# Gated linear attention: three levels of the pair products drained by ScalarE in blocks, and the levels of two tiles interleaved

## The edit

Levels 0, 1 and 2 are no longer kept by VectorE's predicated copy, but by ScalarE, which copies each of their blocks (1, 2 and 4 blocks, for all four heads at once) from PSUM into `weights`. For levels 0 and 1 TensorE also computes only these blocks. The levels of both tiles go through banks 6 and 7 in one interleaved order. ScalarE drains its levels of tile 0 ahead of the two Silu activations and those of tile 1 behind them; VectorE drains levels 3 to 7.

```diff
+    BLOCKED = 3
+    PAIR_ORDER = [(0, 0), (0, 1), (0, 2), (0, 3), (1, 0), (0, 4), (1, 1), (0, 5), (1, 2), (0, 6), (0, 7), (1, 3), (1, 4),
+                  (1, 5), (1, 6), (1, 7)]
+
+    def pair_bank(b, l):
+        return 6 + PAIR_ORDER.index((b, l)) % 2
+
+    def blocks(l):
+
+        m = P >> (l + 1)
+        return [(2 * m * n, 2 * m * n + m, m) for n in range(1 << l)]
...
-            def pair_products(i, b):
-                pe.wait_ge(s[b]["q_ready"], now(i))
-                pe.wait_ge(s[b]["k_ready"], 2 * (i + 2))
-                for l in range(LEVELS + 1):
-                    j = 6 + l % 2
+            def pair_products(i):
+                for b, l in PAIR_ORDER:
+                    j = pair_bank(b, l)
+                    if l == 0:
+                        pe.wait_ge(s[b]["q_ready"], now(i))
+                        pe.wait_ge(s[b]["k_ready"], 2 * (i + 2))
                     free(i, j, f"pair{b}_{l}")
                     for h in range(HEADS):
-                        last = mm(bank[j][:, h * P:(h + 1) * P], k[b][h][:, l, :], q[b][h // 2][:, l, :], True, True)
+                        if l < 2:
+                            for first, asking, m in blocks(l):
+                                last = mm(bank[j][first:first + m, h * P + asking:h * P + asking + m],
+                                          k[b][h][:, l, first:first + m], q[b][h // 2][:, l, asking:asking + m], True,
+                                          True)
+                        else:
+                            last = mm(bank[j][:, h * P:(h + 1) * P], k[b][h][:, l, :], q[b][h // 2][:, l, :], True, True)
                     last.then_inc(full[j], 1)
...
+            def keep_blocks(i, b):
+                for l in range(BLOCKED):
+                    j = pair_bank(b, l)
+                    act.wait_ge(full[j], use(i, j, f"pair{b}_{l}"))
+                    products = bank[j][:, :].rearrange("p (h t) -> p h t", t=P)
+                    for first, asking, m in blocks(l):
+                        last = nc.scalar.copy(weights[b][first:first + m, :, asking:asking + m],
+                                              products[first:first + m, :, asking:asking + m])
+                    last.then_inc(drained[j], 1)
...
+                keep_blocks(i, 0)
                 for b in range(NB):
                     act.wait_ge(drained[4], use(i, 4, f"g{b}"))
                     nc.scalar.activation(silu[b][:, :], silu[b][:, :], ACT.Silu).then_inc(s[b]["silu_ready"], 1)
+                keep_blocks(i, 1)
...
                 for b in range(NB):
-                    for l in range(LEVELS + 1):
-                        j = 6 + l % 2
-                        if l:
-                            dve.wait_ge(drained[6 + (l - 1) % 2], use(i, 6 + (l - 1) % 2, f"pair{b}_{l - 1}"))
+                    for l in range(BLOCKED, LEVELS + 1):
+                        j = pair_bank(b, l)
+                        done = {pair_bank(b, d): d for d in (range(BLOCKED) if l == BLOCKED else (l - 1,))}
+                        for d in done.values():
+                            dve.wait_ge(drained[pair_bank(b, d)], use(i, pair_bank(b, d), f"pair{b}_{d}"))
                         dve.wait_ge(full[j], use(i, j, f"pair{b}_{l}"))
                         dve.sem_inc(dve_gate, 1)
                         nc.vector.copy_predicated(weights[b][:, :, :],
```

More of the change, by code:

```diff
@@ L1724, in gla_stage @@
             5: ["qk0", "decay0", "qk1", "decay1", "kv1"],
-            6: [f"pair{b}_{l}" for b in range(NB) for l in range(0, LEVELS + 1, 2)],
-            7: [f"pair{b}_{l}" for b in range(NB) for l in range(1, LEVELS + 1, 2)]}
+            6: [f"pair{b}_{l}" for b, l in PAIR_ORDER[0::2]],
+            7: [f"pair{b}_{l}" for b, l in PAIR_ORDER[1::2]]}
     with ExitStack() as ctx:
@@ L1895, in outputs @@
                 pe.wait_ge(s[b]["state_ready"], now(i - 1))
-                pe.wait_ge(drained[7], use(i, 7, f"pair{b}_{LEVELS}"))
+                pe.wait_ge(drained[pair_bank(b, LEVELS)], use(i, pair_bank(b, LEVELS), f"pair{b}_{LEVELS}"))
                 pe.wait_ge(drained[3], use(i, 3, f"v{b}"))
@@ L1941, in tile @@
                 gate_sums(i, 1)
-                pair_products(i, 0)
-                pair_products(i, 1)
+                pair_products(i)
                 for b in range(NB):
```

## What the kernel has to compute

```python
h = h + _L1_attn_ref(_layernorm(h, axis=-1), Wq, Wk, Wv, Wg, gk_w1, gk_w2, gk_b2, g_norm_w, Wo)

def _L1_attn_ref(x, ...):          # x: (2, 1024, 256), 4 heads, DK = 64, DV = 128
    q = heads(x @ Wq, DK) * scale
    k = heads(x @ Wk, DK)
    v = heads(x @ Wv, DV)
    gk = heads(jax.nn.log_sigmoid(x @ gk_w1 @ gk_w2 + gk_b2) / GATE_NORM, DK)
    def step(S, inp):
        q_t, k_t, v_t, g_t = inp
        S = S * jnp.exp(g_t)[..., None] + k_t[..., None] * v_t[..., None, :]
        o_t = jnp.einsum('bhk,bhkv->bhv', q_t, S)
        return (S, o_t)
    o = _gla_scan(q, k, v, gk)     # the steps above, over 1024 positions
    g = (x @ Wg).reshape(B, L, N_HEADS, DV)
    rms = o * jax.lax.rsqrt(jnp.mean(o * o, axis=-1, keepdims=True) + EPS)
    return (rms * g_norm_w * (g * jax.nn.sigmoid(g))).reshape(B, L, VALUE_DIM) @ Wo
```

## Where the time went without the edit

| | |
|---|---|
| time, median of 3 runs | 4664.74 us (4657.66 to 4666.64) |
| profiled execution: time, span | 4659.61 us, 4657.9 us |
| busy TensorE, VectorE, ScalarE, GpSimd | 4229.8 us (91%), 3195.7 us (69%), 2601.8 us (56%), 2014.6 us (43%) |
| gated linear attention stage, from its first projection | 3841 to 4358 us of the span |
| in that stretch (517 us) busy TensorE, VectorE, ScalarE, GpSimd | 423.4, 333.3, 183.7, 161.5 us |

### One profiled run, no edit

The page is one execution under the profiler, slowest core; times in us unless marked ns, Lnnn a source line. Parts: engine busy times, 40 slices in busy tenths (PEclk is TensorE's granted clock), DMA queues, the critical chain, the costliest instruction groups (busy, mean ns, idle before and its releaser), DMA issues. The chain is left out here.

```text
span 4657.9 us, 94650 instructions
## 1 busy us (share of the span) xinstructions
PE 4229.8 (91%) x29548; PEld 2833.7 (61%) x29548; DVE 3195.7 (69%) x5647; ACT 2601.8 (56%) x7170; POOL 2014.6 (43%) x1670
## 2 busy tenths in 40 slices
PE   4689995999999999999999999999999968888586
PEld 2434432566666666666666666666666646566574
DVE  4555653777777777777777777777777746666645
ACT  1224442677767776767767776777677733333132
POOL 1001112555555555555555555555555513332344
PEclk8889997999999999999999999999999989898798
DMA  0000003111131112111121113111211124000165
GB/s 19 0 2 1 2 1 140 31 29 33 35 96 32 30 35 87 41 29 35 44 87 30 33 35 96 30 30 35 69 33 29 33 83 148 14 14 9 51 197 156
DMA packets 176605, 224.93 MB, mean 48 GB/s; under 512 B 39559, under 2 KB 153978, under 8 KB 174396
## 3 DMA queue, kind: packets, MB, share of 16 engines
q1 hardware_dynamic: 169596, 206.43, 15.2%
q0 software_dynamic: 6912, 17.31, 1.2%
HBM read 132.79 MB, written 54.54 MB: 40 GB/s over the span
## 5 line engine op out<-in xcount | busy, mean ns | idle before, releaser
L1657 POOL TENSOR_TENSOR lt_turn_s<-lt_raw,lt_rot_s 128x512 f32<-128x512 f32 x384 | 662.5, 1745 | 1041.9 <-DVE lt_ss L1497 1041.9
L1153 PE MATMUL lt_a<-lt_wqkv,lt_xsT 128*128 (+1 forms) x2304 | 1107.1, 604 | 2.6 <-ACT lt_xsT L1367 2.6
L1405 ACT ACTIVATE lt_sm<-lt_sm,lt_minus_max 128x128 f32<-128x128 f32 x1536 | 594.3, 396 | 1.1
L1153 PEld LDWEIGHTS lt_a<-lt_wqkv,lt_xsT 128*128 128x128 f32 x2304 | 401.7, 191 | 312.8 <-issue 297.5
L1662 POOL TENSOR_TENSOR lt_rn<-lt_ss,lt_minus_half 128x16 f32<-128x16 f32 x192 | 560.0, 2916 | 0.0
L1153 PE MATMUL lt_o<-lt_w,lt_yT 128*128 128x341 f32 x1536 | 476.7, 453 | 1.8 <-ACT lt_yT L1426 1.8
L1375 ACT ACTIVATE lt_raw<-lt_a 128x512 f32<-128x512 f32 x384 | 228.3, 595 | 437.8 <-PE lt_a L1153 435.0
L1495 DVE TENSOR_REDUCE lt_ss<-lt_turn_s 128x16 f32<-128x1024 f32 x192 | 233.3, 1215 | 290.4 <-issue 148.9
L1153 PEld LDWEIGHTS lt_o<-lt_w,lt_yT 128*128 128x128 f32 x1536 | 285.8, 191 | 161.4 <-issue 47.5
L1153 PE MATMUL lt_o<-lt_wo,lt_oT 128*128 128x256 f32 x1536 | 347.2, 379 | 0.0
L1505 DVE TENSOR_TENSOR lt_turn_c<-lt_raw,lt_rot_c 128x1024 f32<-128x1024 f32 x192 | 335.4, 1747 | 0.0
(11 more groups left out here) (289 smaller groups left out, 8559.1 us busy)
## 6 DMA issues: line engine op xcount, KB each, us to landing
lt_v_back<-lt_v SPq DMA_DIRECT2D x192, 256.0 KB, 2.9
lt_wqkv<-in_ffn_wqkv SPq DMA_DIRECT2D x6, 3072.0 KB, 11.5
lt_xs<-tower_rows SPq DMA_DIRECT2D x192, 64.0 KB, 1.8
lt_x<-tower_rows SPq DMA_DIRECT2D x96, 128.0 KB, 2.0
tower_rows<-lt_out_tile SPq DMA_DIRECT2D x96, 128.0 KB, 1.8
me_xg<-expert_rows SPq DMA_DIRECT2D x96, 128.0 KB
expert_results<-me_ys SPq DMA_DIRECT2D x96, 128.0 KB, 2.0
lt_w<-in_ffn_w SPq DMA_DIRECT2D x6, 1364.0 KB, 5.8
```

Source lines behind the costliest of these rows:

```text
L1153: return nc.tensor.matmul(out, lhsT, rhs, start=start, stop=stop)
L1405: last = nc.scalar.activation(tile, tile, ACT.Exp, bias=minus_max[b][:, r, e, i:i + 1], accum_out=total[:, r, e, i:i + 1])
L1657: last = nc.gpsimd.tensor_tensor(turn_s[:, half, :, first:first + H2], raw[b][:, half, :, other:other + H2], rot_s[:, half, first:first + ...
```

## Timing with the edit

The kernel needs nearly the same time, 0.47% less.

| | before | after |
|---|---|---|
| time, median of 5 runs each | 4662.5 us (4657.66 to 4666.64) | 4638.88 us (4636.12 to 4642.52) |
| ratio, 95% interval | | 0.9953 (0.9942 to 0.9963) |
| profiled execution: time, span | 4659.61, 4657.9 us | 4642.20, 4640.5 us |
| first projection of the stage to the end of its last output projection | 3841.7 to 4354.5 us, 512.8 us | 3844.5 to 4337.4 us, 492.8 us |

The kernel became 23.6 us faster by the medians. The profiled executions differ by 17.4 us: the stage is 20.0 us shorter and begins 2.8 us later, behind stages that the change does not touch; what follows it takes 303 us in both. The projections of the first pass also lie ahead of the first changed instruction, and they took 3.1 us longer.

What follows compares the result with a forecast made beforehand. TensorE, not VectorE, was taken to set the pair-product stretch; 3.1 us for three levels and about 0.3 us for small blocks make 3.4 us a pass, times 8: 27 us, so 4638 us, 8 times in 10 between 4622 and 4655.

Steps and rivals of the forecast that it cites:

- The step that TensorE and not VectorE sets this stretch: Pair products behind the idle time: two levels take 2.10 us, against 1.95 us of matmuls and 0.73 us of one drain.
- The price of 3.4 us a pass for levels done ahead and small blocks: Levels after 4003.4: 11 instead of 14, three at 1.05 us, 3.1 us, plus about 0.3 us from small blocks.
- The 0.3 us that the small blocks were to save: Level (1, 1), behind TensorE's idle time: its small blocks save about 0.3 us more a pass.
- The step that the slow clock stays: q and k still end at 4001.3, so TensorE still idles about 5 us; the granted clock of 0.50 stays.
- The step that what follows only moves forward: Outputs and normalization, behind the pair products, only move forward.
- The later Silu: Silu comes about 2 us later, GpSimd's gate product behind it; needed only after 4025, so no cost.
- The strongest way to the other side: Finer ScalarE-TensorE hand-offs keep clock 0.50: eight full levels cost about 0.85 us more each, 7 us a pass, about 4692 us; slower 0.06.
- an estimate of 1.0 us: ScalarE's four small copies of level 2 take 1.0 us, within the 2.10 us of a bank's turn.

## Review

### Why the prediction was right, and which of its steps were not

**Main cause of the outcome.** The kernel became 23.6 us faster (4662.5 to 4638.88 us, ratio 0.9953, 0.9942 to 0.9963) because ScalarE drains the first three levels of tile 0 while VectorE still scales q and k, so that TensorE does four levels ahead of its wait and not two, and has 11 levels left behind it and not 14. Call the pair stretch what lies between the last matmul ahead of the pair products and the last drain of a pass; the eight of them took 224.4 us before and 199.5 us after. With the interleaving left out and ScalarE draining tile 0 alone they took 200.7 us, and the kernel 4640.23 us, the gain of the whole change within the spread of the runs. With ScalarE draining tile 1 alone they took 215.6 us, and the kernel 4667.76 us, no gain. With unused matmuls added in TensorE's idle time of both kernels, one pair stretch took 26.19 us before and 22.98 us after in the passes whose granted clock stayed at 1.00 (2.4 GHz). Three levels at 1.05 us are 3.15 us: two that are done ahead, and one that is so because the small level (1, 0) runs in the time before VectorE's first drain.

**The step that TensorE and not VectorE sets this stretch: right.** VectorE drained 13 levels a pass both where ScalarE took tile 0 alone and where it took tile 1 alone, and was busy for 19.2 us in each pair stretch both times; the stretches took 200.7 and 215.6 us in sum. How little VectorE drains is not what counts most, but which drains come early.

**The price of 3.4 us a pass for levels done ahead and small blocks: the right terms, a little large.** The mean was 3.1 us (24.9 us over eight passes), and 3.2 us at full clock. The three levels are as forecast; next to nothing was left of the 0.3 us put down to the small blocks of level (1, 1).

**The 0.3 us that the small blocks were to save: wrong in sign for the kernel.** With levels 0 and 1 computed whole the kernel took 4627.33 us (4621.12 to 4632.86), 11.5 us less than with the blocks (4636.12 to 4642.52). Where the mean granted clock was 0.86 the pair stretches took 24.4 to 24.8 us with blocks and 23.9 to 25.2 us whole, so nothing is seen of a gain of 0.3 us. The whole levels keep TensorE at work for longer ahead of its idle time (3.73 us against 3.19) and half of their stretches had a granted clock of 0.93, where the blocks had 0.80 to 0.86, and took 23.5 to 23.9 us. From the first pair stretch to the last it was 11.2 us less; 6.1 us of it came from the pair stretches and 5.1 us from the code between them, which is the same in both kernels. The forecast priced a block by its matmuls alone. That the shorter work is what lowered the clock fits these numbers but was not isolated.

**The step that the slow clock stays: right, and it had a price that could move.** In the pass read closely, in both kernels, the granted clock fell to 0.50 (1.2 GHz) while TensorE was idle and was back at 1.00 some 4 us after the long run of levels had begun. Filling the idle time of the kernel before with matmuls whose results nobody uses made it 18.3 us faster (4660.8 to 4642.52 us) with nothing done ahead. The forecast took this price as equal on both sides, and for the change it nearly is: a pair stretch takes 28.1 us in the mean against 26.19 us at full clock before, 1.9 us more, and 24.9 against 22.98 us after, 2.0 us more.

**The step that what follows only moves forward: wrong by 1.7 us in the profiled execution.** The projections at the start of a pass are untouched, but they took 194.2 us in sum after and 189.4 before. Of these 4.8 us, 3.1 us are the first pass (granted clock 0.78 against 0.89), ahead of every changed instruction; 1.7 us are one later pass that ran at 0.93 in place of 1.00. The later Silu cost nothing, as forecast: counted from the start of the pair stretch it came 2.6 us later, and GpSimd's gate product behind it ended after 9.6 us in both kernels. In the kernel where ScalarE drained tile 1 alone the clock's effect was large, 8.5 us in the starts behind the first and 6.9 us in the ends of the passes, and ate the 8.8 us that its pair products had gained. The Trainium skill, page "TensorE: Matmul & The Clock Gate", section "What's actually happening", says that how long the slow clock lasts varies from run to run, by where in the gate's own cycle the work happens to begin. The traces agree that it varies for equal work: equal starts took 23.1 or 24.8 us; what decides it they do not show. The same section puts the ramp at under 1% of a typical kernel and warns against fitting to a count. That agrees too, with 18.3 of 4660.8 us (0.4%) for one idle time a pass; but here the gain looked for was no larger.

**The strongest way to the other side, that the hand-offs keep the clock at 0.50 to the end of the stretch and cost 7 us a pass, did not happen.** In the pass read closely two levels took 2.1 us again once the clock was back (last drains at 4014.16 and 4016.24 us), as before. The four small copies of level 2 took 0.85 us against an estimate of 1.0 us.

**The interleaving, for which the prediction claimed nothing, gave nothing.** With all levels of tile 0 ahead of all of tile 1 and the same work for ScalarE, the pair stretches took 194.2 us, 5.3 us less, and the kernel 4631.34 us (4628.83 to 4636.12).

The total was forecast as 27 us off; the medians moved by 23.6 us, and in the profiled executions what lies behind the first changed instruction lost 23.1 us (24.9 us in the pair stretches, less 1.7 us at one start). That the forecast of 4638 us met 4638.88 us to 1 us is in part luck: it took about 3 us too much off 4664.74 us, the median of the three runs then known, which lies 2.2 us above that of five.

### What to carry to other kernels

Where one engine drains another's buffers and is late because its own program has other work first, look for an engine that is idle at that moment, and count the units of work that this moves ahead of the wait; here two more levels and an overlapped third were worth about 3.2 us a pass, while the same draining for the other tile alone gave 1.1 us a pass and no shorter kernel. Work taken off TensorE just where it is about to wait need not be a gain: whole levels instead of small blocks were 11.5 us faster, about half of it in code that is the same in both. Compare variants whose difference is a few tenths of a per cent stretch by stretch, at equal granted clock, before you believe their totals, since stretches that nobody edited moved by as much as the edit, even stretches ahead of it (3.1 us in the first start).

### What the runs showed of the hardware that was not expected

Useless matmuls in TensorE's idle time made a float32 kernel 18.3 us (0.4%) faster, with the granted clock at 1.00 through the stretch: 26.2 us in place of 27.7 to 28.6 us. A chain of passes of equal length settled, in one profiled execution, so that the slow clock fell on the same work each time: six passes on end, each with its start at 0.93 (24.8 us, not 23.1) and its end at 0.87 (13.3 us, not 11.6). And the clock fell with little idle time as well: with the idle time of the changed kernel filled, the added matmuls were followed by a wait of 0.51 us, 0.68 us of small matmuls and a wait of 1.36 us, and the clock then fell to 0.50 in five of eight passes; in the other three, with the same instructions, it stayed at 1.00.
